# A graph attention and quantised FFN kernel: FFN input turned in fp32 ahead of its scale, two weight lows on GpSimd, three reorderings

## The edit

- From chunk `BACK` = 30 on (before: 32) GpSimd makes the lows; VectorE's `k_tile(4)` and `k_tile(5)` hold a tile's low alone.
- The mask's four kinds are `weight_of(0)` to `weight_of(3)`; the last comes behind `q_low(0)`.
- `q_high(2)` comes ahead of `pair_high(39)` on ScalarE.
- `output(1, 1, (0,))` comes ahead of `output(0, 1, (2,))` on TensorE.
- FFN: the normalised rows `V2`, in fp32 and without the scale of the quantisation, are turned on TensorE; ScalarE takes each unit out of PSUM times the reciprocal of the scale, and VectorE rounds it into `xqT`. The turns of bf16 integers and their ScalarE copies out of PSUM are gone. The maximum over partitions is one turn of a broadcast column and one reduction of 128x128. Gate and up alternate in the second half of the depth, Silu takes the place of Sigmoid and a multiplication by the gate, and the last scale goes into the VectorE operation that reads the down product.

```diff
+BACK = 30
...
-        WO, GATE, UP, DOWN, RED = ((0, 6), (7, 4), (5, 2)), (0, 1, 2), (3, 6, 7), (0, 1, 2, 3, 6, 7), ((1, 3), (4, 5))
+        WO, GATE, UP, DOWN, RED = ((0, 6), (7, 4), (5, 2)), (2, 5, 1), (0, 7, 3), (6, 2, 5, 1, 0, 7), (5, 4)
+        TURNED = ((1, 0, 7), (3, 6, 4))
... GpSimd
-            pool.wait_ge(w_low, CPAIR)
-            for c in range(CPAIR, CPAIR + 4):
+            pool.wait_ge(w_low, BACK)
+            for c in range(BACK, CPAIR + 4):
                 low(c, c % RING)
... ScalarE
             pair_high(38)
+            q_high(2)
             pair_high(39)
-            q_high(2)
...
-                act.activation(V2[:, m, :], X[:, m, :], ACT.Identity, bias=nmean[:, m:m + 1]).then_inc(centred, 1)
-            chain.step(act.activation(rs[:, 4, :], kinds[:, 0:NT], ACT.Sigmoid))
-            act.wait_ge(centred, NT)
+                if m < NT - 1:
+                    act.activation(V2[:, m, :], X[:, m, :], ACT.Identity, bias=nmean[:, m:m + 1]).then_inc(centred, 1)
+                    act.wait_ge(centred, m + 1)
+                    act.wait_ge(red_t, m + 1)
+                    act.activation(V2[:, m, :], V2[:, m, :], ACT.Copy, scale=rs[:, 2, m:m + 1]).then_inc(y_scaled, 1)
+            chain.step(act.activation(rs[:, 4, :], kinds[:, 0:NT], ACT.Silu))
             act.wait_ge(x_scaled, 1)
             for hf in range(2):
                 for m in range(NT):
-                    half = V2[:, m, hf * HC:(hf + 1) * HC]
-                    act.activation(half, half, ACT.Copy, scale=rs[:, 5, m:m + 1]).then_inc(t_ready, 1)
-            for k in range(KT // 2):
-                act.wait_ge(xqt_full, k + 1)
-                act.activation(xqT[:, 2 * k:2 * k + 2, :], xq_ps(k % 2), ACT.Copy).then_inc(xqt_evac, 1)
+                    act.wait_ge(yt_full, 2 * m + hf + 1)
+                    act.activation(units[NT * hf + m], turned(hf, m), ACT.Copy, scale=gmx[:, 11:12]
+                                   ).then_inc(t_ready, 1)
... TensorE
             weigh(7, 0)
+            output(1, 1, (0,))
             output(0, 1, (2,))
-            output(1, 1, (0,))
             weigh(7, 1)
...
             output(2, 0, range(4))
+            def turn_y(m, hf):
+                pe.wait_ge(y_scaled, m + 1 if m < NT - 1 else NT + hf)
+                for k in range(4):
+                    kc = 4 * hf + k
+                    ins = pe.transpose(turned(hf, m)[:, k, :], V2[:, m, kc * P:(kc + 1) * P], ident[:, :])
+                ins.then_inc(yt_full, 1)
+            def spread_max(n, at_col, turns):
+                pe.wait_ge(red_t, turns)
+                pe.transpose(PS[:, RED[n], 0:P], gmx[:, at_col:at_col + 1].to_broadcast([P, P]), ident[:, :]
+                             ).then_inc(red_b, 1)
+            turn_y(0, 0)
+            turn_y(0, 1)
             output(2, 1, range(4))
-            reduce_max(0)
-            keep_clock(14)
... (turn_ints and its calls)
+            turn_y(1, 0)
+            turn_y(1, 1)
+            pe.wait_ge(x_added, 2 * NT - 1)
+            keep_clock(12, red_columns, RED[0])
+            spread_max(0, 2, NT)
+            turn_y(2, 0)
+            keep_clock(2, red_columns, WO[2][1])
+            turn_y(2, 1)
+            keep_clock(11, red_columns, WO[2][1])
+            pe.wait_ge(xq_ready, NT)
+            for i in range(IT):
+                gate_up(0, 0, i)
+            gate_up(0, 1, 0)
+            gate_up(0, 1, 1)
+            pe.wait_ge(t_ready, NT + 1)
+            gate_up(0, 1, 2)
+            pe.wait_ge(xq_ready, 2 * NT)
+            for i in range(IT):
+                gate_up(1, 0, i)
+                gate_up(1, 1, i)
+            keep_clock(5, red_columns, RED[1])
+            spread_max(1, 8, NT + 1)
+            keep_clock(11, red_columns, DOWN[0])
... VectorE
-                if CK + 2 + s < CPAIR:
+                if CK + 2 + s < BACK:
                     low(CK + 2 + s)
...
-            for w in range(4):
+            def weight_of(w):
                 chain.step(dve.tensor_scalar(SM[1], kind, kinds[:, w:w + 1], ew[:, 5, w:w + 1], ALU.is_equal, ALU.mult))
                 chain.step(dve.tensor_tensor(mask, mask, SM[1], ALU.add))
-                if w == 0:
-                    k_tile(7)
+            weight_of(0)
+            k_tile(7)
+            weight_of(1)
+            weight_of(2)
...
             q_low(0)
+            weight_of(3)
             k_low(0)
...
+                dve.wait_ge(red_b, n + 1)
+                chain.step(dve.tensor_reduce(gmx[:, 9 + n:10 + n], PS[:, RED[n], 0:P], X_AXIS, ALU.max))
+                return dve.reciprocal(gmx[:, 11 + n:12 + n], gmx[:, 9 + n:10 + n])
...
+            dve.wait_ge(y_scaled, NT - 1)
+            last_y(0)
+            greatest(0).then_inc(x_scaled, 1)
+            last_y(1)
...
-                    dve.wait_ge(t_ready, NT * hf + m + 1)
-                    round_off(V2[:, m, hf * HC:(hf + 1) * HC], xq[hf][:, m, :]).then_inc(xq_ready, 1)
+                    u = NT * hf + m
+                    dve.wait_ge(t_ready, u + 1)
+                    round_off(units[u], xqT[:, 4 * hf:4 * hf + 4, m * P:(m + 1) * P]).then_inc(xq_ready, 1)
...
-                chain.link(dve.scalar_tensor_tensor(ht, PS[0:iw, GATE[i], 0:N], wsc[0:iw, 0, i:i + 1], sg,
+                dve.wait_ge(gu_full, 2 * i + 2)
+                chain.step(dve.scalar_tensor_tensor(ht, PS[0:iw, UP[i], 0:N], wsc[0:iw, 1, i:i + 1], sg,
                                                     ALU.mult, ALU.mult))
...
-                dve.tensor_tensor(V2[:, m, cs], PS[:, DOWN[t], :], ds_bc[:, cs], ALU.mult).then_inc(d_scaled, 1)
+                dve.scalar_tensor_tensor(V2[:, m, cs], PS[:, DOWN[t], :], gmx[:, 10:11], ds_bc[:, cs],
+                                         ALU.mult, ALU.mult).then_inc(d_scaled, 1)
```

More of the change, by code:

```diff
@@ L140, in gnn_ffn @@
         at += IT * N // 2
-        xq = [area.bitcast(BF16).rearrange("p (t c) -> p t c", t=NT)
-              for area in (stage[:, 1, 0:NT * HC // 2], scratch[:, at:at + NT * HC // 2])]
+        units = [area.rearrange("p (k n) -> p k n", k=4)
+                 for area in [V2[:, u // 2, u % 2 * HC:(u % 2 + 1) * HC] for u in range(4)]
+                 + [stage[:, 1, u * HC:(u + 1) * HC] for u in range(2)]]
         ds_bc = stage[:, 0, :]
@@ L159, in wo_chunk, with turned @@
             return [area[i][:, :, :].rearrange("p k n -> p (k n)")[:, at_c:at_c + C] for i in range(2)]
-        def xq_ps(b):
-            return PS[:, 4 + b, :].bitcast(BF16)[:, 0:2 * N].rearrange("p (k n) -> p k n", k=2)
+        def turned(hf, m):
+            return PS[:, TURNED[hf][m], :].rearrange("p (k n) -> p k n", k=4)
         stage_in = [sem(f"stage_in{i}") for i in range(STAGE)]
@@ L218, in gnn_ffn @@
         red_t = sem("red_t")
-        red_m = sem("red_m")
         red_b = sem("red_b")
@@ L224, in gnn_ffn @@
         t_ready = sem("t_ready")
+        y_scaled = sem("y_scaled")
         xq_ready = sem("xq_ready")
-        xqt_full = sem("xqt_full")
-        xqt_evac = sem("xqt_evac")
+        yt_full = sem("yt_full")
+        x_added = sem("x_added")
         scales_ready = sem("scales_ready")
@@ L234, in gnn_ffn @@
         d_full = sem("d_full")
-        ds_scaled = sem("ds_scaled")
         d_scaled = sem("d_scaled")
@@ L644, in _ @@
                 for m in range(NT):
-                    half = V2[:, m, hf * HC:(hf + 1) * HC]
-                    act.activation(half, half, ACT.Copy, scale=rs[:, 5, m:m + 1]).then_inc(t_ready, 1)
-            for k in range(KT // 2):
-                act.wait_ge(xqt_full, k + 1)
-                act.activation(xqT[:, 2 * k:2 * k + 2, :], xq_ps(k % 2), ACT.Copy).then_inc(xqt_evac, 1)
+                    act.wait_ge(yt_full, 2 * m + hf + 1)
+                    act.activation(units[NT * hf + m], turned(hf, m), ACT.Copy, scale=gmx[:, 11:12]
+                                   ).then_inc(t_ready, 1)
             act.wait_ge(scales_ready, 1)
             for i, (_, iw) in enumerate(I_TILES):
-                act.wait_ge(gu_full, i + 1)
-                act.activation(sig[0:iw, i, :], PS[0:iw, GATE[i], 0:N], ACT.Sigmoid,
+                act.wait_ge(gu_full, 2 * i + 1)
+                act.activation(sig[0:iw, i, :], PS[0:iw, GATE[i], 0:N], ACT.Silu,
                                scale=wsc[0:iw, 0, i:i + 1]).then_inc(sig_ready, 1)
@@ L659, in _ @@
                                scale=gmx[0:iw, 12:13]).then_inc(ht_ready, 1)
-            act.wait_ge(dsbc_in, 16)
-            act.activation(ds_bc, ds_bc, ACT.Copy, scale=gmx[:, 10:11]).then_inc(ds_scaled, 1)
         @block.tensor
@@ L669, in _, with keep_clock @@
             pe.wait_ge(consts, 11)
-            def keep_clock(n, columns=slice(0, N)):
+            def keep_clock(n, columns=slice(0, N), bank=0):
                 for _ in range(n):
-                    pe.matmul(PS[:, 0, columns], wide[:, 0:P], wide[:, 0:columns.stop - columns.start],
+                    pe.matmul(PS[:, bank, columns], wide[:, 0:P], wide[:, 0:columns.stop - columns.start],
```

(53 more changed lines are left out.)

## What the kernel has to compute

```python
def gnn(x, ...):
    q = x @ wq.T + bq; k = x @ wk.T + bk; v = x @ wv.T + bv
    q2 = (q @ wiq.T + biq).reshape(N, H, D).transpose(1, 0, 2)   # k2, v2 the same way
    mask = -inf everywhere, softplus(edge_type_weights)[edge_type - 1] at [src, dst]
    attn = softmax(einsum('hnd,hmd->hnm', q2, k2) * scale + mask)
    return (attn @ v2, heads joined) @ wo.T + bo

def act_fake_quant(x, clip):
    scale = sigmoid(clip) * max(abs(x)) / 127        # over the whole tensor
    return clip(round(x / scale), -128, 127) * scale

def ffn(x):
    xq = act_fake_quant(x, clip_x)
    gate, up = xq @ quant(w_gate).T, xq @ quant(w_up).T      # 352 columns each
    h = act_fake_quant(silu(gate) * up, clip_down)
    return h @ quant(w_down).T

x = x + gnn(layernorm(x), ...)
x = x + ffn(layernorm(x))
```

## Where the time went without the edit

| | before |
|---|---|
| median of three runs | 362.67 us |
| the profiled execution's own time | 361.37 us |
| its span | 359.3 us |
| TensorE matmul, busy | 324.9 us (90%) |
| VectorE, busy | 243.7 us (68%) |
| ScalarE, busy | 178.3 us (50%) |
| GpSimd, busy | 190.2 us (53%) |
| mean granted clock of TensorE | 0.981 |
| chain that ended last | PE 50%, DMA 15%, DVE 15%, issue 9%, POOL 7%, ACT 3% |

### One profiled run, no edit

One profiled execution on the slowest core, in us unless ns is written; L12 is line 12 of the kernel. 1 busy time (PEld: TensorE's weight loads), 2 busy tenths in 40 slices (PEclk: granted clock), 3 DMA queues, 4 the chain that ended last, 5 costly groups with the idle time before them and its releaser, 6 DMA issues.

```text
span 359.3 us, 5793 instructions
## 1 busy us (share of the span) xinstructions
PE 324.9 (90%) x1983; PEld 292.0 (81%) x1983; DVE 243.7 (68%) x612; ACT 178.3 (50%) x331; POOL 190.2 (53%) x249
## 2 busy tenths in 40 slices
PE   5699999999999999999796999999999989967870
PEld 5599998778999999989795999999999778844530
DVE  4856797973086544489573867978879772977475
ACT  1542354764853333333383867768669572127320
POOL 6866665757687675059927175473565752000012
PEclk9999999999999999999998999999999999998996
DMA  7499337475044336433313130321311421000004
GB/s 265 166 336 328 121 101 235 141 238 186 26 132 161 119 117 196 180 116 117 117 62 117 60 117 2 117 68 52 118 47 71 132 105 60 0 0 0 2 0 175
DMA packets 16186, 42.23 MB, mean 118 GB/s; under 512 B 3496, under 2 KB 5920, under 8 KB 16160
## 3 DMA queue, kind: packets, MB, share of 16 engines
q1 hardware_dynamic: 13248, 39.40, 32.2%
q0 software_dynamic: 2064, 1.80, 1.7%
q10 hardware_dynamic: 848, 0.70, 0.6%
HBM read 38.51 MB, written 3.37 MB: 117 GB/s over the span
## 4 chain that ended last, share of the span: by engine, by line
PE 50%; DMA 15%; DVE 15%; issue 9%; POOL 7%; ACT 3%; POOLq 0%; DVEq 0%; ACTq 0%; SPq 0%
PE PS L691 33%; DMA codes<-ecol,place 11%; POOL codes L405 6%; PE PS L817 4%; PE PS L805 4%; PE PS L793 4%; PE PS L948 2%; DMA scratch<-codes 2%; DVE later L1021 2%; DVE scratch L1110 1%; PE PS L674 1%; DMA X<-in_x 1%; DVE X L1286 1%; DVE scratch L1109 1%; DVE V L1283 1%
## 5 line engine op out<-in xcount | busy, mean ns | idle before, releaser
L389 POOL TENSOR_TENSOR ring<-stage,ring 128x256 fp32r<-128x256 f32 x120 | 92.4, 805 | 50.9 <-ACT ring L475 50.8
L691 PE MATMUL PS<-XT,ring 128*128 128x384 f32 x576 | 102.8, 336 | 1.5 <-DVE AT L1009 0.5
L691 PEld LDWEIGHTS PS<-XT,ring 128*128 128x128 f32 x576 | 99.7, 188 | 2.4 <-issue 1.5
L405 POOL DMA_INDIRECT codes<-ecol,place x51 | 59.2, 1161 | 25.2 <-issue 12.0
L475 ACT ACTIVATE ring<-stage 128x1024 fp32r<-128x1024 f32 x52 | 54.4, 1059 | 35.7 <-DMA stage<-in_weights 35.4
L1047 DVE TENSOR_TENSOR ring<-stage,ring 128x1024 fp32r<-128x1024 f32 x22 | 26.9, 1224 | 21.4 <-ACT ring L475 21.3
L691 PE MATMUL PS<-AT,ring 128*128 128x384 f32 x192 | 36.9, 348 | 3.4 <-DVE Q L1119 3.4
L691 PEld LDWEIGHTS PS<-AT,ring 128*128 128x128 f32 x192 | 34.6, 196 | 5.2 <-issue 4.9
L691 PE MATMUL PS<-QT,ring 128*128 128x384 f32 x192 | 35.7, 340 | 2.8 <-DVE Q L1119 2.0
L567 ACT ACTIVATE scratch<-scratch,smx 128x384 f32<-128x384 f32 x48 | 28.9, 604 | 14.5 <-DVE smx L1132 14.5
L691 PEld LDWEIGHTS PS<-QT,ring 128*128 128x128 f32 x192 | 33.1, 188 | 3.7 <-POOL ring L389 3.4
(11 more groups left out here) (181 smaller groups left out, 473.6 us busy)
## 6 DMA issues: line engine op xcount, KB each, us to landing
stage<-in_weights SPq DMA_DIRECT2D x56, 512.0 KB
V<-in_w_gate_up SPq DMA_DIRECT2D x4, 512.0 KB, 3.7
codes<-scratch SPq DMA_DIRECT2D x3, 576.0 KB, 6.6
scratch<-codes POOLq DMA_DIRECT2D x3, 576.0 KB, 5.6
X<-in_x SPq DMA_DIRECT2D x3, 512.0 KB, 5.0
out<-X SPq DMA_DIRECT2D x6, 256.0 KB, 2.1
scratch<-in_w_gate_up SPq DMA_DIRECT2D x2, 512.0 KB, 3.8
V<-in_w_down SPq DMA_DIRECT2D x5, 176.0 KB, 3.6
```

The source lines that it names most:

```text
L389: ins = pool.tensor_tensor(ring[1][:, slot, piece], stage[:, slot % STAGE, piece], ring[0][:, slot, piece].bitcast(F32), ALU.subtract)
L405: pool.indirect_dma_start(codes[b].rearrange("(n a) -> n a", a=1), bass.IndirectOffsetOnAxis(ap=place[:, t:t + 1], axis=0), ecol[:, VAL, t ...
L691: ins = pe.matmul(outs, lhs[a], rhs[b], start=start and n == 0, stop=stop and n == 2, skip_group_check=True)
```

## Expected

The prediction took the limit to alternate between TensorE and its waits for VectorE, a GpSimd low and the FFN's scale chains. Gains of 3.3, 2.6, 1.4 and 4.7 us sum to 12.0; keeping 11.2 gave 351.5 us, range 347.5 to 356.

## Timing with the edit

Change in run time: -3.5%.

The changed kernel takes 349.82 us (median of four runs, 348.84 to 353.26), the kernel before 362.43 us beside it; the ratio is 0.9653 with a 95% interval of 0.9571 to 0.9735. The forecast was 351.5 us.

A forecast was written before the change was run, and what follows sets the result against it.

The forecast's parts named there:

- K stage: Chunk 30's low made on GpSimd while VectorE awaits the edges; chunk 34 starts once chunk 33 ends; gain 3.3 us.
- Chunk 37: Moving the Q high removes TensorE's 3.36 us wait, but the late high still delays the next exponentials; gain 2.6 us.
- Output projection: Six matmuls, about 1.4 us, run while a GpSimd low of 2.38 us is made.
- FFN: Eight turns cost 0.9 us, returned by the shorter maximum; last scale moves from 344.2 to about 339.5; gain 4.7 us.
- The condition named for a slower kernel: GpSimd's contended lows, near 5 us each, pace chunks 30 to 35 while the FFN's granted clock halves: about 366 us.
- The clock in the FFN: Granted clock might halve through gate, up and down, adding 11.7 us against the 4.7 us gain.

## Afterwards

### Why the prediction was right, and where single steps missed

The main cause of the gain is idle time of TensorE taken away at four places, while its work stayed (324.9 us busy before, 324.3 after): by the traces 3.6 us ahead of chunk 34, 3.0 us at chunk 37, 1.3 us in the output projection and 4.3 us in the FFN, 12.3 us with rounding. The medians differ by 12.6 us; the two profiles differ by 11.3 us, as the edges landed 1.0 us later in that of the changed kernel. The forecast had 3.3, 2.6, 1.4 and 4.7, 12.0 in sum, and kept 11.2 of it for 351.5 us; 349.8 us was measured. So close a hit is in part luck: within the steps errors offset each other, as told below, and a second set of runs of the same kernel had its median at 351.15 us.

- **K stage, forecast 3.3 us, measured 3.6.** It said that the low of chunk 30 could be made while VectorE waits for the edges, and that the Q low would no longer stand behind the mask's last kind. Both hold: the low took 2.81 us in that pause, and chunk 34 started 19.9 us after the mask's first addition instead of 23.6. What missed is that chunk 34 would start as chunk 33 ends: it waits 0.45 us for GpSimd's low of its weights. So the wait of 1.96 us gave 1.5, not all of it; chunk 33 ended 2.1 us earlier, where 1.3 was counted, and the two errors offset each other. With the lows of chunks 30 and 31 alone put back on VectorE it started 2.0 us later, with the mask's last kind alone put back ahead of the Q low 2.5 us later. Both were needed, and their prices do not add up.
- **Chunk 37, forecast 2.6 us, measured 3.0.** It took the wait of 3.36 us as the whole price, less 0.8 us for exponentials that still stand behind the late high. Both sizes were off, and the errors offset each other. In the kernel before TensorE idled for 3.36 us, and the granted clock was 0.51 through the next 2.47 us, so that the chunk and the weighting behind it came 1.5 us later still; that went too. In exchange the turns of the next probabilities wait (0.53 and 0.74 us), and the way to chunk 38 is 1.7 us longer, not 0.8: 8.9 us from the start of chunk 37, against 8.7 before, 1.5 of them by the low clock. The other 0.2 us was lost ahead of chunk 37, where a turn waits 0.18 us for VectorE. With the Q high alone put back, wait, dip and the 3.0 us returned.
- **Output projection, forecast 1.4 us, measured 1.3.** Six matmuls run while a low of 2.4 us is made, and TensorE's wait for it fell from 1.55 to 0.19 us. This was read from the two traces and not tried alone.
- **FFN, forecast 4.7 us, measured 4.3.** The eight fp32 turns cost 0.88 us ahead of the last output (forecast 0.9), and the shorter maximum gives it back: from VectorE's last addition of an output to ScalarE's first take it is 4.90 us instead of 5.90. From ScalarE's first take to the last gate or up matmul it is 2.5 us less (325.99 to 339.71 before, 318.91 to 330.14 after), as forecast. The step that was mis-sized is the rest: the last scale comes 4.4 us earlier by that mark, not 4.7, because VectorE's series of three products and maxima, 4.2 us from 327.66, ends after the matmuls and sets it; and from there to the end it is 15.23 us instead of 15.05, as the VectorE operation that now multiplies twice takes 1.41 us for two instead of 1.29. With the old FFN put back alone the way from the mask's first addition to the end was 5.7 us longer, 1.4 us of it because that FFN was itself slower than in the kernel before; with the old order of gates and ups in the new FFN the last scale came 1.1 us later.
- **The condition named for a slower kernel**, contended lows near 5 us that pace chunks 30 to 35 and a halved clock in the FFN, came true in a small part. Five lows beside VectorE's mask took 9.06 us for two and 14.39 for three, 4.5 to 4.8 us each on average, against 2.81 for the one in the pause, and they do set chunk 34: the chain to it runs through the low of chunk 31 (5.09 us), the load of chunk 33 (3.17 us) and the lows of chunks 33 and 34 (9.99 us). But they started early enough to cost 0.45 us there. VectorE paid as well: its addition of a kind takes 1.8 us beside a low, where the mask's first addition, of the same 128x1152, took 1.36 us in the kernel before with GpSimd idle. The Trainium skill ("SBUF — State Buffer", section "SBUF: two separate sides") says that VectorE and GpSimd take turns at one shared port pair by an exclusive lock, also where a VectorE operation with two SBUF inputs meets a GpSimd operation that reads SBUF. The trace agrees: 4.5 to 4.8 against 2.81 us for a low.
- **The clock in the FFN** stayed at full speed in the changed kernel: its 48 matmuls took 7.97 us in both of its profiles, and the granted clock was 1.00 over all of them. It was the old FFN that was exposed: before, 0.60 over the spare matmuls that follow a wait of TensorE, and in the kernel with the old FFN put back alone 0.70 over the down matmuls, 5.77 us for 18. The Trainium skill ("TensorE: Matmul & The Clock Gate", section "What's actually happening") has the array's clock at one of two levels by how busy the array was before. The trace agrees: 0.51 behind the idle stretch ahead of chunk 37, 1.00 there once the wait was gone.

### What to carry to other kernels

An in-order engine that waits for data, with work in its queue that needs none of it, is the place to look first: moving that work to an idle engine, or ahead of the wait, gave some 8 of the 12 us here without touching what TensorE computes. Where one chunk waits for two engines, price each gate from the trace and open both; undoing one tells little of what the other is worth. And count a wait of TensorE with what follows it: look at the granted clock of the stretch behind, as a wait of 3.4 us cost near 5 here before part of it was given back.

### What the runs showed of the hardware

- Three waits of TensorE, of 3.36, 3.27 and 3.17 us, were each followed by a granted clock of 0.50 to 0.52: at once behind the first two, and behind the third after 1.0 us at 1.00 (0.50 from 174.76 to 177.26). The matmuls right behind took 1.5 us longer: 5.98 and 5.94 instead of 4.43 us for 24, and 4.95 instead of 3.40 for 18. Behind the wait of 1.96 us in the kernel before, 18 matmuls took 3.39 us.
- A low of 128x1024 on GpSimd takes 2.81 us while VectorE rests and 5.09 us, by the chain of waits from 150.21, beside VectorE's mask.
- Eight fp32 turns of 128x128 cost 0.88 us between matmuls that run on.
